# A scale search moved to turned tiles, inside an eight-core Flamingo-style block on Trainium2

## Chip, cores, metric

One Trainium2 chip, one program on 8 NeuronCores, two cores to a batch entry; the cores do not talk to each other. The metric is the device time in microseconds of the slowest core. PE is TensorE, DVE VectorE, ACT ScalarE, POOL GpSimd, SP SyncE.

## Reference

Four gated layers run on x of 4 x 512 x 512, each an attention over the context and a feed-forward network. Only one part matters here, the second layer's network: its two weight matrices (2048 x 512 and 512 x 2048) are quantised in blocks of 64, and every core does that for both matrices in full. The search over scales:

```python
SHRINKS = np.linspace(0.4, 1.0, 16); QMAX = 15; BLOCK = 64
wb = w.reshape(O, I // 64, 64)
base = jnp.maximum(jnp.max(jnp.abs(wb), axis=-1, keepdims=True), 1e-08) / QMAX
for s in SHRINKS:
    scale = base * s
    deq = jnp.clip(jnp.round(wb / scale), -QMAX, QMAX) * scale
    err = jnp.sum((deq - wb) ** 2, axis=-1, keepdims=True)
    upd = err < best_err
    best_err = jnp.where(upd, err, best_err)
    best_scale = jnp.where(upd, scale, best_scale)
deq = jnp.clip(jnp.round(wb / best_scale), -QMAX, QMAX) * best_scale
```

## The kernel before

The weights are laid out as 128 rows of 16384, cut into 16 groups of 1024 (16 blocks of 64 a row). A step of the search is one group with one of 16 shrinks, 256 steps in all. The work is written out as slots: every engine's program calls `search.slots(search.<engine>_slot, ..., count)` at fixed places between the work of the running stage, and slot i does the part of step i minus a lag. All engines run in order and wait by semaphores. Stages end with a barrier of all engines.

A group is prepared by `take_absolute` (ACT), `build_unit` (DVE: the blocks' maxima, base, and the weights in units of 0.04 of it, `ss_unit`), `take_high` (ACT, a float16 half), `take_low` (DVE, the rest) and `stack_part` (four DMAs from ACT's queue that stack the halves' rows for the matmuls). Per step: POOL (`pool_slot`, L288) turns the unit into a rounded, clipped level in uint8, up to `RING` = 6 steps ahead of `differed`; PE (L311, L314) forms level times shrink minus unit in PSUM, with two column groups of 64 for the two halves of the rows, in banks 4 to 7 (6 and 7 in the latent attention); ACT (L358) squares two banks of 512 into `ss_error`; DVE (L394) sums blocks of 64. After 16 steps `choose` (DVE, L443 to L448) takes the best shrink.

The stages around: the opening; the graph attention (`gat_stage`: 8 slots first, then one after each half of a round, 12 rounds for each of two layers); `norm_stage`; the broadcast network (`broadcast_ffn_stage`: after each of eight weight pieces, which ACT and DVE split into a float16 and a bfloat16 half (L1206), 4 slots; then four rounds of a one-row network, in each of which DVE has runs of 3+3, 2 and 8 slots between its waits); the latent weights (`latent_weights_stage`: 59 slots, DVE has no other work); the latent attention (`latent_stage`: 4 slots, then two after each half of a head's round; DVE takes maxima from PSUM (L1669), copies, thresholds (L1769, L1771), normalises (L1678)). When the search has ended, `load_raw`, `round_raw` and `clip_levels` round the weights with the scales found. The fourth layer's parts follow, without the search.

## Time and profile before

| | |
|---|---|
| median of 2 runs | 1282.78 us (1281.51 to 1284.06) |
| the profiled execution | 1279.41 us, span of its slowest core 1277.6 us |
| spans of the cores | 1261.6 to 1277.6 us |
| mean granted PE clock of that core | 0.85 |
| busy: PE, DVE, ACT, POOL | 902.9, 918.0, 665.7, 399.5 us |

All rows are of core 5, the slowest. A row of a stretch has its start and end, its length, then busy us with the count of instructions in brackets for PE, PEld (weight loads), DVE, ACT and POOL, then the granted PE clock as a share of full speed, the busy share of the DMA engines, and GB/s. A group row has line, engine, operation, output<-input with partitions and elements, count | busy us, mean ns of one | idle time of the engine before them, and what ended it. A f32 matmul shows as two records.

### The profile page before, as it was taken

How to read it: one execution, taken by the hardware profiler on the slowest of the kernel's cores; microseconds unless marked ns; L12 is line 12 of the kernel's file. 1: busy time of each engine (PE TensorE's matmuls, PEld its weight loads, DVE VectorE, ACT ScalarE, POOL GpSimd, SP SyncE). 2: the span in 40 equal slices, each digit the busy share in tenths (PEclk: the TensorE clock that was granted, in tenths of full speed). 3: DMA queues.
4: the chain of work that ended last, by engine and by line, in shares of the span. 5: the costliest groups of instructions: out<-in, count | busy, mean ns of one | idle time of the engine just before them, and what ended most of it. 6: DMA issues, size and time to landing. Idle time of an engine off the chain costs nothing. (4 is left out here: it accounts for less than half of the span.)

```text
span 1277.6 us, 15688 instructions; the slowest of 8 cores (1261.6 to 1277.6 us)
## 1 busy us (share of the span) xinstructions
PE 902.9 (71%) x5224; PEld 441.7 (35%) x5224; DVE 918.0 (72%) x1512; ACT 665.7 (52%) x1252; POOL 399.5 (31%) x377
## 2 busy tenths in 40 slices
PE   2777769785435577784798766788765686868947
PEld 1233334332112122221453222435434552326524
DVE  5557783768579489998978669978868796744750
ACT  2567544554456166663677646543465424843521
POOL 3511120210435045551745243300000006942800
PEclk9678778879667788887899889999998896968969
DMA  7200000000642101011861010001130003413500
GB/s 209 62 1 1 26 9 1 26 9 26 190 134 75 56 25 26 26 34 41 278 225 34 30 29 18 1 1 66 66 131 21 1 1 107 141 59 111 157 9 17
DMA packets 27105, 79.14 MB, mean 62 GB/s; under 512 B 4593, under 2 KB 6258, under 8 KB 23058
## 3 DMA queue, kind: packets, MB, share of 16 engines
q1 hardware_dynamic: 20610, 67.38, 16.6%
q10 hardware_dynamic: 6416, 10.76, 3.2%
q8 instruction: 43, 0.70, 0.2%
q14 instruction: 36, 0.29, 0.1%
HBM read 69.20 MB, written 0.52 MB: 55 GB/s over the span
## 5 line engine op out<-in xcount | busy, mean ns | idle before, releaser
L288 POOL TENSOR_SCALAR ss_below<-ss_unit 128x1024 uint8<-128x1024 f32 x256 | 286.0, 1117 | 499.9 <-PE psum L314 423.2
L311 PE MATMUL psum<-ss_stack,ss_minus 128*64 128x512 f16 x1024 | 242.5, 433 | 148.2 <-ACT ss_error L358 117.3
L394 DVE TENSOR_REDUCE ss_errors<-ss_error 128x16 f32<-128x1024 f32 x256 | 298.9, 1211 | 43.3 <-ACT ss_error L358 38.9
L358 ACT ACTIVATE ss_error<-psum 128x512 f32<-128x512 f32 x512 | 272.7, 609 | 70.2 <-PE psum L314 38.8
L314 PE MATMUL psum<-ss_below,ss_add 128*64 128x512 fp8e4 x1024 | 239.5, 425 | 0.0
L311 PEld LDWEIGHTS psum<-ss_stack,ss_minus 128*64 128x64 f16 x1024 | 70.8, 117 | 312.1 <-issue 245.4
L314 PEld LDWEIGHTS psum<-ss_below,ss_add 128*64 128x64 bf16 x1024 | 74.8, 120 | 29.8 <-issue 18.4
L2218 POOL CAST gq_ident<-ident 128x128 f16<-128x128 f32 x1 | 0.3, 289 | 224.2 <-POOLq L64 224.2
L769 PE MATMUL psum<-gat_probs_t,gat_feat 128*64 128x512 f32 (+1 forms) x128 | 55.2, 586 | 12.4 <-ACT gat_sum_t L853 12.4
L925 DVE COPY gat_probs_t<-psum 128x512 f32<-128x512 f32 (+1 forms) x32 | 17.7, 552 | 51.9 <-PE psum L757 51.9
L1769 DVE MAX8 th_top<-th_work 128x8 f32<-128x512 f32 x80 | 54.8, 685 | 0.1
L1771 DVE MATCH_REPLACE8 th_work<-th_top,th_work 128x512 f32<-128x512 f32 x80 | 54.0, 676 | 0.0
L757 PE MATMUL psum<-ident,gat_scores 128*128 128x128 f32 x192 | 32.4, 313 | 26.4 <-DVE gat_probs_t L925 18.4
L2418 DVE TENSOR_REDUCE gq_nmx<-psum 128x1 f32<-128x512 f32 x64 | 41.4, 685 | 12.6 <-PE psum L2271 12.6
L2121 POOL TENSOR_TENSOR w_low<-s_whole,w_high 128x512 bf16<-128x512 f32 x32 | 37.4, 1200 | 37.8 <-ACT w_high L2107 37.8
L845 ACT ACTIVATE gat_probs_t<-psum 128x512 f32<-128x512 f32 (+1 forms) x32 | 15.8, 494 | 48.0 <-PE psum L757 48.0
L2356 ACT ACTIVATE gq_probs_t<-psum 128x512 f32<-128x512 f32 x64 | 36.3, 603 | 8.5 <-PE psum L2282 8.4
L820 ACT ACTIVATE gat_scores<-psum,gat_self 128x512 f32<-128x512 f32 x48 | 29.5, 687 | 18.8 <-PE psum L736 18.8
L757 PEld LDWEIGHTS psum<-ident,gat_scores 128*128 128x128 f32 x192 | 23.8, 158 | 38.5 <-DVE gat_probs_t L925 22.2
L829 ACT ACTIVATE gat_scores<-gat_scores,gat_nmx 128x512 f32<-128x512 f32 x48 | 34.3, 741 | 3.4 <-DVE gat_nmx L912 3.4
L1581 PE MATMUL psum<-lat_probs_t,lat_v_cur 128*128 128x256 f32 x128 | 32.5, 399 | 4.1 <-ACT lat_lat_t L1642 4.1
L769 PEld LDWEIGHTS psum<-gat_probs_t,gat_feat 128*64 128x64 f32 x128 | 20.5, 166 | 42.1 <-issue 38.1
(441 smaller groups left out, 1867.7 us busy)
## 6 DMA issues: line engine op xcount, KB each, us to landing
ss_w<-in_w_quantised SPq DMA_DIRECT2D x16, 512.0 KB, 4.1
ss_stack<-ss_halves ACTq DMA_DIRECT2D x64, 128.0 KB, 2.6
bf_whole<-in_d_w SPq DMA_DIRECT2D x4, 1024.0 KB, 7.9
le_store<-in_d_w SPq DMA_DIRECT2D x4, 1024.0 KB
lw_wq<-in_Wq SPq DMA_DIRECT2D x4, 1024.0 KB, 9.0
out_weights<-in_Wo SPq DMA_DIRECT2D x4, 1024.0 KB, 6.6
ss_w<-in_w_quantised SPq DMA_DIRECT2D x4, 1024.0 KB, 4.9
ss_unit<-in_w_quantised SPq DMA_DIRECT2D x4, 1024.0 KB, 5.9
```

Source lines behind the costliest of these rows:

```text
L288: self.nc.gpsimd.tensor_scalar(self.below[:, n % self.RING, :], self.unit[:, g % self.UNITS, :], -1.0 / (FIRST + s), QMAX, ALU.mult, ALU.a ...
L311: nc.tensor.matmul(acc[half(row), :], self.minus[:], self.stack[:, g % self.UNITS, row, at], start=True, stop=False)
L314: last = nc.tensor.matmul(acc[half(row), :], self.add[:, s, half(row)], self.below[:, n % self.RING, at].bitcast(F8), start=False, stop=True)
L358: self.nc.scalar.activation(self.error[:, n % self.ERRORS, k * 512:(k + 1) * 512], self.psum[:, self.bank_of[2 * n + k], :], ACT.Square, b ...
L394: nc.vector.tensor_reduce(self.errors[:, g % 2, :, s], self.blocks(self.error[:, n % self.ERRORS, :]), AX.X, ALU.add).then_inc(self.summed, 1)
L757: last = nc.tensor.transpose(psum[:, TURNED[m % 2], t * P:(t + 1) * P], scores[:, h % RING, t, m * P:(m + 1) * P], ident[:])
L769: last = nc.tensor.matmul(psum[half, PV, 0:nt * P], feat[:, m, h * FO:(h + 1) * FO], probs_t[:, h % 2, m, 0:nt * P], start=(m == 0), stop= ...
L1769: self.nc.vector.max(self.top[:, t, :], self.work[:, t, :]).then_inc(self.taken, 1)
L1771: self.nc.vector.match_replace(self.work[:, t, :], self.top[:, t, :], self.work[:, t, :], LOWEST).then_inc(self.taken, 1)
L2121: self.nc.gpsimd.tensor_tensor(low, place, high, ALU.subtract).then_inc(self.low_ready, 1)
L2356: nc.scalar.activation(probs_t[:, p % PROBS, 1 - n % 2, n // 2 * 2:n // 2 * 2 + 2, :].rearrange("p m n -> p (m n)"), psum[:, TRANSPOSED + ...
L2418: nc.vector.tensor_reduce(nmx[:, p % 2, t, half:half + 1], psum[:, NATURAL + u % RING, :], AX.X, ALU.max, negate=True).then_inc(maxed, 1)
```

## The change

POOL's level stays (now positive: times 1/(FIRST + s), then min 15). The tiles are turned: PE transposes the scaled weights in eight 128 x 128 blocks, ACT copies them to `ss_unit`, so that the partition dimension is the place in two blocks of 64 and the free dimension is the row. DVE takes the difference in one scalar_tensor_tensor from uint8 level and f32 unit. ACT squares 1024 elements in place. PE sums over the partitions with f32 matmuls against 0/1 columns (`ss_pick`), four per step of 256 columns, in four column groups of 32, accumulating all 16 shrinks in one bank; at a group's end ACT copies the sums, PE turns them back, and `choose` reads them from PSUM. The halves, the stack with its DMAs and `take_low` are gone; banks 6 and 7 are used throughout. Lags: DVE 1, ACT 2, PE 5 slots (before: PE 1, ACT 2, DVE 4).

```diff
-    ADD, SQUARE, SUM = 1, 2, 4
+    DIFFER, SQUARE, SUM = 1, 2, 5
     SLOTS = STEPS + SUM
     RING = 6
-    ERRORS = 5
+    ERRORS = 7
     UNITS = 2
+    ROWS = 32
+    BANK_PAIR = (6, 7)
+    BY_POOL = ()
...
     def load(self, sp, g):
-        wait(sp, self.unit_ready, g - 1)
+        wait(sp, self.turned, 2 * (g - 1))
...
+    def pool_slot(self, pool, i):
+        g, s = self.tile_and_shrink(i)
+        if i < self.STEPS:
+            wait(pool, self.unit_ready, 2 * (g + 1))
+            self.wait_differences(pool, i - self.RING)
+            self.nc.gpsimd.tensor_scalar(self.level[:, i % self.RING, :], self.unit[:, g % self.UNITS, :],
+                                         1.0 / (FIRST + s), QMAX, ALU.mult, ALU.min).then_inc(self.rounds, 1)
...
-            self.nc.gpsimd.tensor_scalar(self.below[:, n % self.RING, :], self.unit[:, g % self.UNITS, :],
-                                         -1.0 / (FIRST + s), QMAX, ALU.mult, ALU.add).then_inc(self.rounds, 1)
...
+    def differ(self, dve, n):
+
+        g, s = self.tile_and_shrink(n)
+        dve.wait_ge(self.rounds, n + 1)
+        wait(dve, self.summed, n - self.ERRORS + 1)
+        self.nc.vector.scalar_tensor_tensor(self.error[:, n % self.ERRORS, :], self.level[:, n % self.RING, :],
+                                            float(FIRST + s), self.unit[:, g % self.UNITS, :],
+                                            ALU.mult, ALU.subtract).then_inc(self.differed[0], 1)
+
+    def turn_unit(self, pe, g, half, bank):
+
+        nc = self.nc
+        pe.wait_ge(self.scaled, g + 1)
+        if half:
+            pe.wait_ge(self.unit_ready, 2 * g + 1)
+        else:
+            wait(pe, self.sums_copied, g - 1)
+        for q in range(4):
+            at = half * 512 + q * P
+            last = nc.tensor.transpose(self.psum[:, bank, q * P:(q + 1) * P], self.wt[:, g % 2, at:at + P],
+                                       self.ident[:])
+        last.then_inc(self.turned, 1)
...
     def pe_slot(self, pe, i):
-        nc, n = self.nc, i - self.ADD
+        g, at = i // SHRINKS, i % SHRINKS
+        if at == 7 and g + 1 < self.GROUPS:
+            self.turn_unit(pe, g + 1, 0, self.bank(g + 1))
+        if at == 10 and g + 1 < self.GROUPS:
+            self.turn_unit(pe, g + 1, 1, self.bank(g + 1))
+        if at == 13 and 1 <= g <= self.GROUPS:
+            self.turn_sums(pe, g - 1)
+        n = i - self.SUM
...
+        pe.wait_ge(self.squared, n + 1)
+        columns = self.error[:, n % self.ERRORS, :].rearrange("p (k q n) -> p q k n", k=2, q=4)
+        for q in range(4):
+            last = self.nc.tensor.matmul(
+                self.sum_place(g, slice(q * self.ROWS, (q + 1) * self.ROWS)),
+                self.pick[:, s, :], columns[:, q], start=(s == 0), stop=(s == SHRINKS - 1))
+        last.then_inc(self.summed, 1)
...
+        if at == 6 and 1 <= g <= self.GROUPS:
+            self.copy_sums(act, g - 1)
+        if at == 8 and g + 1 < self.GROUPS:
+            self.copy_unit(act, g + 1, 0, self.bank(g + 1))
+        if at == 11 and g + 1 < self.GROUPS:
+            self.copy_unit(act, g + 1, 1, self.bank(g + 1))
...
-        wait(act, self.summed, n - self.ERRORS + 1)
-        for k in range(2):
-            act.wait_ge(self.differed, 2 * n + k + 1)
-            self.nc.scalar.activation(self.error[:, n % self.ERRORS, k * 512:(k + 1) * 512],
-                                      self.psum[:, self.bank_of[2 * n + k], :],
-                                      ACT.Square, bias=QMAX * (FIRST + n % SHRINKS)).then_inc(self.squared, 1)
+        self.wait_difference(act, n)
+        error = self.error[:, n % self.ERRORS, :]
+        self.nc.scalar.activation(error, error, ACT.Square).then_inc(self.squared, 1)
...
-            dve.wait_ge(self.squared, 2 * n + 2)
-            nc.vector.tensor_reduce(self.errors[:, g % 2, :, s],
-                                    self.blocks(self.error[:, n % self.ERRORS, :]),
-                                    AX.X, ALU.add).then_inc(self.summed, 1)
+        n = i - self.DIFFER
+        if 0 <= n < self.STEPS and not self.of_pool(n):
+            self.differ(dve, n)
         g, at = i // SHRINKS, i % SHRINKS
         if at == 4 and g + 1 < self.GROUPS:
             self.build_unit(dve, g + 1)
-        if at == 7 and g + 1 < self.GROUPS:
-            self.take_low(dve, g + 1)
-        if at == 12 and 1 <= g <= self.GROUPS:
+        if at == 15 and 1 <= g <= self.GROUPS:
             self.choose(dve, g - 1)
```

`of_pool` is false for every step, as `BY_POOL` is empty; `wait_differences(eng, n)` waits until differences 0 to n are made. `build_unit` now scales `ss_w` in place.

## Rows read from the trace of the kernel before

**Rows 1.** Stretches of the stages with the search; columns in the section above.

```profile
37.00:322.00 285.00, 213.75 (x944) 97.93 (x944) 193.27 (x374) 156.88 (x325) 62.55 (x56) 0.81 0.06 16
330.00:404.00 74.00, 37.21 (x224) 15.47 (x224) 56.63 (x49) 43.66 (x65) 40.05 (x35) 0.69 0.53 171
447.00:590.00 143.00, 108.69 (x836) 38.23 (x838) 124.77 (x175) 88.55 (x166) 66.93 (x63) 0.85 0.12 30
604.00:723.00 119.00, 102.32 (x664) 47.13 (x664) 98.15 (x102) 86.21 (x159) 65.84 (x59) 0.94 0.46 147
760.00:885.00 125.00, 97.19 (x524) 49.17 (x524) 106.92 (x175) 65.47 (x141) 28.56 (x27) 0.99 0.07 22
```

**Rows 2.** The page, costliest groups: the search's own, by line and engine.

```profile
L288 POOL TENSOR_SCALAR ss_below<-ss_unit 128x1024 uint8<-128x1024 f32 x256 | 286.0, 1117 | 499.9 <-PE psum L314 423.2
L311 PE MATMUL psum<-ss_stack,ss_minus 128*64 128x512 f16 x1024 | 242.5, 433 | 148.2 <-ACT ss_error L358 117.3
L394 DVE TENSOR_REDUCE ss_errors<-ss_error 128x16 f32<-128x1024 f32 x256 | 298.9, 1211 | 43.3 <-ACT ss_error L358 38.9
L358 ACT ACTIVATE ss_error<-psum 128x512 f32<-128x512 f32 x512 | 272.7, 609 | 70.2 <-PE psum L314 38.8
```

**Rows 3.** One line's instructions: L288 on GpSimd, min/median/max in ns.

```profile
L288 POOL TENSOR_SCALAR ss_below<-ss_unit x256: 1044/1045/2962, 36.9 to 834.9; 128x1024 uint8<-128x1024 f32 x128
```

**Rows 4.** Timeline, VectorE in three stretches: start, us, engine, line, operation.

```profile
102.37 0.89 DVE L912 TENSOR_SCALAR gat_nmx<-gat_mx 128x4 f32<-128x4 f32 x1
...
609.19 9.10 DVE L394 TENSOR_REDUCE ss_errors<-ss_error 128x16 f32<-128x1024 f32 x8
...
785.03 1.75 DVE L1678 TENSOR_SCALAR lat_probs<-lat_probs,lat_rden 128x512 f32<-128x512 f32 x2
```

**Rows 5.** Timeline: L444 and L445 with GpSimd idle, then beside its passes.

```profile
173.97 0.42 DVE L444 TENSOR_TENSOR ss_errors<-ss_errors,ss_best 128x256 f32<-128x256 f32 x1
174.43 0.42 DVE L445 SCALAR_TENSOR_TENSOR ss_errors<-ss_errors,ss_shrink 128x256 f32<-128x256 f32 x1
...
605.74 4.52 POOL L288 TENSOR_SCALAR ss_below<-ss_unit 128x1024 uint8<-128x1024 f32 x4
...
606.14 0.92 DVE L444 TENSOR_TENSOR ss_errors<-ss_errors,ss_best 128x256 f32<-128x256 f32 x1
607.09 1.14 DVE L445 SCALAR_TENSOR_TENSOR ss_errors<-ss_errors,ss_shrink 128x256 f32<-128x256 f32 x1
```

**Rows 6.** Timeline, start of the latent attention: GpSimd and two-input VectorE instructions.

```profile
736.99 4.83 POOL L288 TENSOR_SCALAR ss_below<-ss_unit 128x1024 uint8<-128x1024 f32 x4
...
738.34 1.14 DVE L1660 TENSOR_TENSOR lat_rot<-lat_rows,lat_tables 128x256 f32<-128x256 f32 x1
739.51 1.41 DVE L1661 TENSOR_TENSOR lat_rows<-lat_rows,lat_tables 128x512 f32<-128x512 f32 x1
```

**Rows 7.** Groups by line and form: nearest kin of what is added or removed.

```profile
L378 DVE TENSOR_TENSOR ss_halves<-ss_unit,ss_halves 128x1024 f16<-128x1024 f32 x16 | 21.5, 1343 | 1.1 <-ACT ss_halves L325 1.1
...
L2004 PE MATMUL psum<-ident,qw_w 128*128 128x128 f32 x128 | 19.5, 300 | 18.0 <-DVE qw_w L1976 10.4 <-DVE w_proj_low L1984 3.9 <-DVE w_fc_low L1984 3.7
...
L1976 DVE SCALAR_TENSOR_TENSOR qw_w<-ss_error,qw_negative 128x2048 f32<-128x2048 int8 x8 | 18.1, 2282 | 0.0
...
L321 ACT ACTIVATE ss_w<-ss_w 128x1024 f32<-128x1024 f32 x16 | 17.0, 1065 | 10.3 <-issue 5.5 <-DMA ss_w<-in_w_quantised 4.8
```

**Rows 8.** Timeline of PE: matmuls in four column groups, and in two.

```profile
448.41 0.64 PE L1138 MATMUL psum<-bf_d_low,bf_turned_parts 128*32 128x512 bf16 x4
...
648.29 1.08 PE L1398 MATMUL psum<-lw_wq,lw_small 128*64 128x512 f32 x4
649.20 0.39 PE L311 MATMUL psum<-ss_stack,ss_minus 128*64 128x512 f16 x2
649.41 0.39 PE L314 MATMUL psum<-ss_below,ss_add 128*64 128x512 fp8e4 x2
```

**Rows 9.** Stretch with the four column groups; its clock follows the engines.

```profile
448.00:451.00 3.00, 2.99 (x32) 1.09 (x32) 2.19 (x2) 0.00 (x0) 0.00 (x0) 0.50 0.00 0
```

More of the change, by code:

```diff
@@ L270, in sp_slot @@
             self.load(sp, 2)
-        if at == 6 and g + 3 < self.GROUPS:
+        if at == 12 and g + 3 < self.GROUPS:
             self.load(sp, g + 3)
@@ new lines, in differ_pool @@
+    def differ_pool(self, pool, n):
+        nc = self.nc
+        g, s = self.tile_and_shrink(n)
+        error = self.error[:, n % self.ERRORS, :]
+        pool.wait_ge(self.rounds, n + 1)
+        wait(pool, self.summed, n - self.ERRORS + 1)
+        nc.gpsimd.tensor_scalar(error, self.level[:, n % self.RING, :], float(FIRST + s), None,
+                                ALU.mult).then_inc(self.multiplied, 1)
+        pool.wait_ge(self.multiplied, self.differences(n, True))
+        nc.gpsimd.tensor_tensor(error, error, self.unit[:, g % self.UNITS, :],
+                                ALU.subtract).then_inc(self.differed[1], 1)
@@ new lines, in turn_sums, with bank, sum_place @@
+    def turn_sums(self, pe, g):
+        pe.wait_ge(self.sums_copied, g + 1)
+        pe.wait_ge(self.unit_ready, 2 * min(g + 3, self.GROUPS))
+        for k in range(2):
+            last = self.nc.tensor.transpose(self.psum[:, self.bank(g), k * P:(k + 1) * P],
+                                            self.sums[:, k * P:(k + 1) * P], self.ident[:])
+        last.then_inc(self.sums_turned, 1)
+    def bank(self, g):
+        return self.BANK_PAIR[g % 2]
+    def sum_place(self, g, rows=slice(0, P)):
+        return self.psum[rows, self.bank(g), 0:self.GL // 4]
@@ L296, in pe_slot @@
         if n == 0:
-            pe.wait_ge(self.consts, 1)
-            pe.wait_ge(self.minus_ready, 1)
-        pe.wait_ge(self.stacked, 64 * (g + 1))
-        pe.wait_ge(self.rounds, n + 1)
-        for k in range(2):
-            at = slice(k * 512, (k + 1) * 512)
-            u = 2 * n + k
-            bank = self.bank_of[u] = self.banks[u % len(self.banks)]
-            acc = self.psum[:, bank, :]
-            if bank in self.users:
-                pe.wait_ge(self.squared, self.users[bank] + 1)
-            self.users[bank] = u
-            half = lambda row: slice(row * ROWS, (row + 1) * ROWS)
-            for row in range(2):
-                nc.tensor.matmul(acc[half(row), :], self.minus[:], self.stack[:, g % self.UNITS, row, at],
-                                 start=True, stop=False)
-            for row in range(2):
-                last = nc.tensor.matmul(acc[half(row), :], self.add[:, s, half(row)],
-                                        self.below[:, n % self.RING, at].bitcast(F8), start=False, stop=True)
-            last.then_inc(self.differed, 1)
+            pe.wait_ge(self.consts, 3)
+        if s == 0:
+            wait(pe, self.chosen, g - 1)
+            pe.wait_ge(self.unit_ready, 2 * (g + 1))
+        pe.wait_ge(self.squared, n + 1)
[5 more added lines that the diff above has]
+        last.then_inc(self.summed, 1)
     def take_absolute(self, act, g):
@@ L321, in take_absolute, with copy_unit, copy_sums @@
         self.nc.scalar.activation(wt, wt, ACT.Abs).then_inc(self.absolute, 1)
[L323 to L340 removed]
+    def copy_unit(self, act, g, half, bank):
+        act.wait_ge(self.turned, 2 * g + half + 1)
+        self.wait_differences(act, (g - 1) * SHRINKS - 1)
+        self.nc.scalar.activation(self.unit[:, g % self.UNITS, half * 512:(half + 1) * 512], self.psum[:, bank, :],
+                                  ACT.Copy).then_inc(self.unit_ready, 1)
+    def copy_sums(self, act, g):
+        act.wait_ge(self.summed, (g + 1) * SHRINKS)
+        wait(act, self.sums_turned, g)
+        self.nc.scalar.activation(self.sums[:], self.sum_place(g),
+                                  ACT.Copy).then_inc(self.sums_copied, 1)
     def act_slot(self, act, i):
@@ L539, in _ @@
             def _(pe):
+                pe.wait_ge(ident_in, 16)
+                for half in range(2):
+                    search.turn_unit(pe, 0, half, half)
                 thresholds.similarities(pe, graph, psum)
@@ L546, in _ @@
                 search.take_absolute(act, 0)
-                search.take_high(act, 0)
-                search.stack_part(act, 0, 0)
-                search.stack_part(act, 1, 0)
+                for half in range(2):
+                    search.copy_unit(act, 0, half, half)
                 act.wait_ge(var_ready, 1)
```

122 lines of the change are left out of this document (47 added, 75 removed).

## Prediction

> **What bounds the kernel now.** I read the stretches of the stages first [rows 1]. The search takes 256 steps (16 groups of 16 shrinks) as slots inside four stages: the graph attention (37 to 322 us, 56 slots), the broadcast network (32 slots in 330 to 404, 64 in 447 to 590), the latent weights (604 to 723, 59 slots) and the latent attention (to 885, the rest). In each, look at which engine has the least idle time. VectorE has it in 330 to 404 (56.6 of 74), in 447 to 590 (124.8 of 143) and in 760 to 885 (106.9 of 125); in 604 to 723 PE (102.3), VectorE (98.2) and ScalarE (86.2 of 119) are close; in the graph stage PE leads (213.8 of 285). Then the groups of instructions [rows 2]: per step GpSimd has one pass, PE eight matmuls, ScalarE two squares of 0.61 us, VectorE one reduction of 1.21. GpSimd waits 423 us for PE, so it is never the bound; PE waits 117 us for ScalarE's squares, which must free its banks. GpSimd's pass is 1.045 us in the median but reaches 2.96 [rows 3]: something holds it. So, last, what it and VectorE do to each other, as the change swaps a VectorE instruction with one tensor input for one with two. Reductions do not notice GpSimd: eight of them come every (9.10 - 1.21) / 7 = 1.13 us in a stretch that it fills [rows 4]. Instructions with two inputs in SBUF do notice. L445 takes 0.42 us with GpSimd idle and ends 0.46 after L444; with GpSimd running it takes 1.14 and ends 1.17 after L444 [rows 5]. L1661, on 512 elements, ends 1.44 us after L1660 [rows 6]. A one-input pass from SBUF to SBUF suffers too: L912 takes 0.89 us for four elements, and two L1678 take 1.75 [rows 4]. So the two engines take turns, pass by pass.
>
> The Trainium skill warns of just this (GPSIMD Engine Reference, § 8 Key points: GpSimd shares its SBUF interfaces with VectorE and contends with instructions in a 2-port mode or with two SBUF inputs); the trace agrees, and the rule speaks against the change.
>
> **The change, part by part.** (1) VectorE's step. The reduction (1.21 us) becomes a scalar_tensor_tensor over 1024 elements from uint8 and f32. Its own time: L1976, int8 with f32 on 2048 elements, takes 2.28 [rows 7], and 256 elements take 0.42 [rows 5], so 1.04 ns an element and 1.22 us for 1024: no dearer alone. In turn with GpSimd: the cycles of 1.17 us at 256 and 1.44 at 512 [rows 5, 6] grow by 1.05 ns an element, so 1.98 us at 1024. Against 1.13 that is 0.85 us a stalled step. Bounds: 0.71 us (1.17 - 0.46, the nearest measured difference) and 1.045 (a whole pass). I take 0.85, since both larger cycles lie on its line. It can't be below nothing, since the pass alone is no shorter than the reduction.
>
> The Trainium skill has a rule that would go further (Vector Engine (DVE) Microarchitecture Reference, § 7 Points that are easy to get wrong: a scalar_tensor_tensor with two non-bf16 SBUF sources has its throughput halved). L1976 has two such sources at 1.04 ns an element; the trace speaks against it, and it stands below as a rival.
>
> (2) How often. GpSimd runs up to RING = 6 levels ahead, and each finished difference releases one pass. In a run of k differences in a row I take it that the second starts before the released pass does, each later one stands behind one, and what follows the run stands behind one more if it is of the sensitive kind: k - 1 stalls. Passes that fall on reductions, on reads of PSUM or on VectorE's idle time cost nothing; build_unit and choose hold some 2 such a group.
> - Graph stage, start: 7 differences while GpSimd fills its ring, 6 x 0.85 = 5, and 3 more steps than before at this point (the pipeline is shorter) 3 x 1.13 = 3: +8. In the rounds each difference stands alone: L934 now stalls behind it, L912 no longer: nothing. PE's share (4) gives back about 8. Sum 0.
> - 330 to 404: 8 runs of 4: 24 stalls less 4 covered = 20 x 0.85 = 17; take_low is gone for two groups (1.34 each [rows 7]), -2. VectorE's waits for ScalarE behind the first absorb about 2: +13.
> - 447 to 590: a round of the network has runs of 6, 2 and 8: 13 stalls less 2 covered = 11 x 0.85 = 9.4, take_low -1.3: 8.1 a round, 32 in four. VectorE is idle 18 of 143 us; I let a third absorb it: +27.
> - 604 to 723: VectorE has nothing but the search, so all 59 are one run, less 9 covered: 50 x 0.85 = 42, less 3.7 x 1.34 = 5: 98 + 37 = 135 us of work against 119 of stage: +17 with little idle left.
> - 730 on: 4 differences at the start (+2), then pairs. One pair a head is followed by maxima from PSUM (free), the other by L1678: 1.5 stalls x 10 heads x 0.85 = 13, less 3 for take_low; half hidden in the first part by PE's relief: +9. Sum +11.
>
> (3) ScalarE. One square of 1024 in place for two of 512 from PSUM. L321, 1024 in place, takes 1.065 [rows 7]; two squares keep it busy 272.7 / 256 = 1.065 [rows 2]: nothing. take_high (1.05 a group) goes, two copies of 512 and one of 256 come, 0.6 + 0.6 + 0.4: +0.5 us a group, hidden by its idle time everywhere; uncovered it would be 8 us in all.
>
> (4) PE. Eight matmuls of 512 columns, two at a time in two column groups (L311's half of them 242.5 us, 0.95 a step with their ends [rows 2], L314's as much), become four f32 matmuls of 256 columns in four groups. Two f32 matmuls of 512 in two groups have the next matmul start 649.20 - 648.29 = 0.91 us later, though the row lists four records for them [rows 8]; four 16-bit ones in four 32-column groups are through in 0.64 us [rows 8] at a granted clock of 0.50, the lower level of 1.2 GHz [rows 9]. So four f32 of half the length should take about 0.45 at full clock if the four overlap, 1.8 if none do. I take 0.5, nearest to L1398. At full clock the eight take 4 x 0.21 = 0.85, a pair every 649.41 - 649.20 [rows 8]. PE saves some 0.35 us a step, twice that at the low clock; transposes cost it 10 x 0.3 = 3 us a group (L2004: 19.5 us for 64 transposes [rows 7]), 0.2 a step. The waits of PE for squares (117 us) go too, since it now stands three slots behind ScalarE. Where PE isn't last, this buys nothing; it buys 8 us in the graph stage (16 rounds x 2 steps, a quarter us each).
>
> (5) The DMAs of ss_stack (64 of them) and their waits go; a new unit must be turned and copied by ACT's slot 11 before GpSimd, 6 ahead, may start the next group at about slot 10. That costs GpSimd one or two slots of its lead of 6: nothing. If that lead were gone, about a us a group. The opening's memsets and transposes lie beside the inputs' loads: nothing, or 1 us.
>
> **Sum.** 0 + 13 + 27 + 17 + 11 = +68 us. The profiled execution took 1279.4 us (span 1277.6), 3.4 under the median of 1282.8. 1279.4 + 68 = 1347; on the median's footing 1351. I say 1350.
>
> **The rivals.** *Covered*: the stalls happen but fall into VectorE's idle time. It has 17 + 18 + 21 + 18 us of it in the four stretches; 8 + 15 + 32 + 37 + 12 = 104 us of added work less 74 is +30, less 10 for PE: 1300. For it: waits in one engine move with the others. Against: in 447 to 590 VectorE's work is one chain between waits. It decides if the extra work per network round stays under 4.5 us. *Released*: PE's 117 us of waits and 90 us or more of matmuls were on the path through the rounds, and VectorE's stalls are rare because its passes and GpSimd's fall side by side. A quarter of the 207 us is 52, less 15 of stalls: 1246. For it: the graph stage has PE in front. Against: 0.85 us per stall comes from measured cycles. It decides if fewer than a quarter of the differences meet a pass. *Clock*: PE works less and its granted clock falls; in 330 to 404, with PE busy 50%, it is 0.69, in 760 to 885, at 78%, it is 0.99 [rows 1]. At 0.7 in the last two search stages PE's own work of some 60 us each grows by 25 each, on top of the stalls, of which VectorE hides 15: 1350 + 35 = 1385. *No overlap*: the four f32 matmuls run one after another, 1.8 us a step. In 604 to 723 PE would need 102 - 59 x 0.85 + 59 x 1.8 = 158 us, +39 in place of +17; in the graph stage its 213.8 us grow by 56 x 0.95 = 53, of which I count 40: 1410. It decides from about 1.1 us a step, where PE passes VectorE. *Half rate*: with a uint8 input beside f32 VectorE runs at half its rate, for which only the int8 of L1976 is against: 1024 x 1.04 ns = 1.07 us more on 256 steps, of which four fifths count, +219: 1570. This is what the Trainium skill's rule on two non-bf16 sources (same page as in (1)) would do here. Half rate and no overlap are also how the change could fail to do what it says.
>
> **How the numbers follow.** Chances: the forecast 0.62, covered 0.14, released 0.12, clock 0.06, no overlap 0.04, half rate 0.02. The predicted time is the forecast's, 1350. Its own spread: at 0.71 a stall and more absorbed it falls to about 1325, at 1.045 and nothing absorbed it rises to 1395. The range is 1290 to 1400: it leaves out released, no overlap and half rate (0.18). About 2% (1257 to 1308) is what a measurement of this kernel tells from no change. Slower: 0.62 + 0.06 + 0.04 + 0.02, less 0.02 for the forecast's low end, 0.72; the same 0.16; faster 0.12.
>
> **What would show it.** In the profile after, the differences' mean should be 1.7 to 2.0 us where runs are long (604 to 723) against a minimum of 1.22, GpSimd's pass should rise over 1.5 us on average, and VectorE should be busy nearly all of 604 to 723, which should last some 135 us. 447 to 590 should last about 170. ScalarE's square should be 1.06. PE's search work should fall under 1 us a step, with no wait for squares. I am wrong if differences stay at 1.2 to 1.3 us on average, if VectorE shows waits for GpSimd's level instead, or if the rounds of the graph stage shorten by more than 1 us each.

## The result, and the profile after

The changed kernel takes 1707.68 us (median of 11 runs, 1702.84 to 1734.89) against 1281.4 (10 runs): ratio 1.334, 95% interval 1.3306 to 1.3375. That is 426 us slower. Ratios and intervals here leave out executions in which the cores of a die ran longer at a lower granted clock; medians and ranges keep them. I had forecast 1350 with a range to 1400, so the sign was right and the prediction wrong: most of the loss comes from something that it did not price.

The page after, of the slowest core: busy time of each engine, then the rows of GpSimd, of PE's clock, and the groups that answer to [rows 2].

```profile
span 1705.4 us, 15524 instructions; the slowest of 8 cores (1695.3 to 1705.4 us)
...
PE 928.4 (54%) x5384; PEld 440.1 (26%) x5384; DVE 927.6 (54%) x1495; ACT 669.6 (39%) x1028; POOL 1222.9 (72%) x364
...
POOL 1996758479999999997999999899990000086440
PEclk8567887755567655656556566566778978878888
...
L300 POOL TENSOR_SCALAR ss_level<-ss_unit 128x1024 uint8<-128x1024 f32 x256 | 1118.4, 4369 | 128.2 <-POOLq L63 53.9
L324 DVE SCALAR_TENSOR_TENSOR ss_error<-ss_level,ss_unit 128x1024 f32<-128x1024 uint8 x256 | 332.3, 1305 | 496.8 <-POOL ss_level L300 482.6
L415 ACT ACTIVATE ss_error<-ss_error 128x1024 f32<-128x1024 f32 x256 | 269.3, 1057 | 556.7 <-DVE ss_error L324 547.8
L377 PE MATMUL psum<-ss_error,ss_pick 128*32 128x256 f32 x2048 | 219.2, 534 | 270.3 <-ACT ss_error L415 241.9
```

VectorE, ScalarE and PE are as busy as before within 26 us each, in a span that is 428 us longer. Only GpSimd has changed: 1222.9 us against 399.5, and its busy digits are nearly all 9 from the second quarter to the end of the search. Read the last column of the four groups as a chain: PE waits for ScalarE, ScalarE for VectorE, VectorE for GpSimd's level (483 us), and GpSimd hardly for anyone. In [rows 2] it was the other way round: GpSimd waited 423 us for PE. Its pass went from a mean of 1.117 us to 4.369.

GpSimd's line L300 in the profile after (minimum, median, maximum of one in ns), to set beside [rows 3]:

```profile
L300 POOL TENSOR_SCALAR ss_level<-ss_unit x256: 3624/4663/4717, 38.7 to 1277.0; 128x1024 uint8<-128x1024 f32 x128
```

The shape and the types are those of before. What differs is the pair of operations: multiply then add before (L288), multiply then min after (L300). Not one of the 256 passes is under 3.62 us, which speaks against contention, as that should leave some short; the first experiment tests it.

The timeline after, early in the latent weights, shows a step:

```profile
809.90 26.30 POOL L300 TENSOR_SCALAR ss_level<-ss_unit 128x1024 uint8<-128x1024 f32 x6 [9.46 <-POOLq L63]
...
818.30 1.23 DVE L324 SCALAR_TENSOR_TENSOR ss_error<-ss_level,ss_unit 128x1024 f32<-128x1024 uint8 x1 [3.52 <-POOL ss_level L300]
819.56 1.06 ACT L415 ACTIVATE ss_error<-ss_error 128x1024 f32<-128x1024 f32 x1 [3.69 <-DVE ss_error L324]
...
820.67 1.08 PE L377 MATMUL psum<-ss_error,ss_pick 128*32 128x256 f32 x8 [4.11 <-ACT ss_error L415]
...
823.05 1.23 DVE L324 SCALAR_TENSOR_TENSOR ss_error<-ss_level,ss_unit 128x1024 f32<-128x1024 uint8 x1 [3.52 <-POOL ss_level L300]
```

One step every 823.05 - 818.30 = 4.75 us: one GpSimd pass. The whole search in one stretch after, columns as in [rows 1]:

```profile
37.00:1286.00 1249.00, 601.36 (x3408) 243.87 (x3409) 639.97 (x937) 470.38 (x666) 1119.10 (x259) 0.64 0.09 29
```

GpSimd is busy in 1119 of 1249 us; no other engine passes 640. The granted clock is 0.64 where it was 0.69 to 0.99 [rows 1], with PE idle more than half of the time; that is no cause of the loss, since PE itself waits (241.9 us for ScalarE's squares).

Stage by stage, in us, between the first instructions of each stage in the profiled executions, for three kernels (the second is the first experiment below):

| | before | turned, add | after |
|---|---|---|---|
| opening and graph attention | 330.1 | 328.8 | 350.7 |
| broadcast network | 274.4 | 303.0 | 459.1 |
| latent weights | 125.7 | 145.5 | 282.4 |
| latent attention | 233.9 | 233.1 | 298.6 |
| the rest, without search | 313.5 | 313.2 | 314.6 |

### The profile page after: what moved, and what is told of

Read it like the earlier page. It is cut to its first block and busy times, and to the rows that moved or that the text cites. A ratio compares the mean times of both kernels' runs of the same rounds, so it can differ in the third digit from the quotient of the medians.

```text
span 1705.4 us, 15524 instructions; the slowest of 8 cores (1695.3 to 1705.4 us)
## 1 busy us (share of the span) xinstructions
PE 928.4 (54%) x5384; PEld 440.1 (26%) x5384; DVE 927.6 (54%) x1495; ACT 669.6 (39%) x1028; POOL 1222.9 (72%) x364
## 5 line engine op out<-in xcount | busy, mean ns | idle before, releaser
L300 POOL TENSOR_SCALAR ss_level<-ss_unit 128x1024 uint8<-128x1024 f32 x256 | 1118.4, 4369 | 128.2 <-POOLq L63 53.9
L324 DVE SCALAR_TENSOR_TENSOR ss_error<-ss_level,ss_unit 128x1024 f32<-128x1024 uint8 x256 | 332.3, 1305 | 496.8 <-POOL ss_level L300 482.6
L415 ACT ACTIVATE ss_error<-ss_error 128x1024 f32<-128x1024 f32 x256 | 269.3, 1057 | 556.7 <-DVE ss_error L324 547.8
L377 PE MATMUL psum<-ss_error,ss_pick 128*32 128x256 f32 x2048 | 219.2, 534 | 270.3 <-ACT ss_error L415 241.9
L377 PEld LDWEIGHTS psum<-ss_error,ss_pick 128*32 128x32 f32 x2048 | 55.4, 132 | 421.8 <-ACT ss_error L415 297.6
L338 PE MATMUL psum<-ident,ss_w 128*128 128x128 f32 x128 | 30.1, 380 | 145.9 <-DVE ss_w L427 82.2
L338 PEld LDWEIGHTS psum<-ident,ss_w 128*128 128x128 f32 x128 | 19.7, 190 | 169.7 <-issue 90.8
L1605 PE MATMUL psum<-lat_k_cur,lat_q_cur 64*128 64x512 f32 x64 | 26.6, 915 | 43.9 <-ACT lat_probs L1655 43.9
L1635 PE MATMUL psum<-out_weights,lat_lat_t 128*128 128x512 f32 x64 | 33.2, 666 | 16.5 <-DVE x_own L1745 13.7
L346 PE MATMUL psum<-ident,ss_sums 128*128 128x128 f32 x32 | 9.0, 377 | 50.6 <-ACT ss_unit L391 50.5
```

What stands on the lines that cost most here:

```text
L300: self.nc.gpsimd.tensor_scalar(self.level[:, i % self.RING, :], self.unit[:, g % self.UNITS, :], 1.0 / (FIRST + s), QMAX, ALU.mult, ALU.mi ...
L324: self.nc.vector.scalar_tensor_tensor(self.error[:, n % self.ERRORS, :], self.level[:, n % self.RING, :], float(FIRST + s), self.unit[:, g ...
L338: last = nc.tensor.transpose(self.psum[:, bank, q * P:(q + 1) * P], self.wt[:, g % 2, at:at + P], self.ident[:])
L377: last = self.nc.tensor.matmul(self.sum_place(g, slice(q * self.ROWS, (q + 1) * self.ROWS)), self.pick[:, s, :], columns[:, q], start=(s = ...
L415: self.nc.scalar.activation(error, error, ACT.Square).then_inc(self.squared, 1)
```

## The experiments

### 1. The pass by itself, in both kernels

Two theories stood at the start: GpSimd's pair of operations is slow in itself; or its pass is fast and VectorE's new two-input difference holds it. Three kernels tell them apart. The first keeps the whole change but makes the level as before, as 15 - level, with the sign and the constant put right later:

```diff
-                                         1.0 / (FIRST + s), QMAX, ALU.mult, ALU.min).then_inc(self.rounds, 1)
+                                         -1.0 / (FIRST + s), QMAX, ALU.mult, ALU.add).then_inc(self.rounds, 1)
...
-                                            float(FIRST + s), self.unit[:, g % self.UNITS, :],
+                                            -float(FIRST + s), self.unit[:, g % self.UNITS, :],
...
-        self.nc.scalar.activation(error, error, ACT.Square).then_inc(self.squared, 1)
+        self.nc.scalar.activation(error, error, ACT.Square,
+                                  bias=QMAX * (FIRST + n % SHRINKS)).then_inc(self.squared, 1)
```

> The changed kernel with one thing put back: GpSimd forms 15 minus the level by multiply and add, as the kernel before does, in place of multiply and min; VectorE multiplies by minus the shrink, and the offset comes back as the bias of the square. Everything else of the change stays. Theory 1 (the operation): GpSimd's pass of 4.37 us comes from the pair multiply, min itself; then the pass falls to 1.1 to 1.9 us, VectorE's differences rise to 1.7 to 2.0 us where runs are long, and the kernel takes what was forecast for the change, 1320 to 1395 us. Theory 2 (the port): the pass is long because VectorE's two-input difference of each step holds it back; then the pass stays above 4 us and the time near 1700 us.

Measured: 1325.34 us against 1282.81, ratio 1.0326 (1.027 to 1.0381), inside the range that I gave. 382 of the 426 us are gone with one pair of operations. The groups of this kernel:

```profile
L300 POOL TENSOR_SCALAR ss_level<-ss_unit 128x1024 uint8<-128x1024 f32 x256 | 418.1, 1633 | 428.7 <-DVE ss_error L324 320.4
L324 DVE SCALAR_TENSOR_TENSOR ss_error<-ss_level,ss_unit 128x1024 f32<-128x1024 uint8 x256 | 394.3, 1587 | 29.6 <-PE psum L377 12.7
L415 ACT ACTIVATE ss_error<-ss_error 128x1024 f32<-128x1024 f32 x256 | 269.3, 1058 | 192.7 <-DVE ss_error L324 182.9
```

GpSimd waits for VectorE again (320 us), and VectorE has 29.6 us of idle time before its differences: the picture that I had predicted for the change.

The second puts the new pair into the kernel before, and nothing else (the level's sign is carried by PE's constants):

```diff
-            last = nc.gpsimd.tensor_scalar(self.add[:, s, :], self.ident[:], -SUBNORMAL * (FIRST + s), None, ALU.mult)
+            last = nc.gpsimd.tensor_scalar(self.add[:, s, :], self.ident[:], SUBNORMAL * (FIRST + s), None, ALU.mult)
...
-                                         -1.0 / (FIRST + s), QMAX, ALU.mult, ALU.add).then_inc(self.rounds, 1)
+                                         1.0 / (FIRST + s), QMAX, ALU.mult, ALU.min).then_inc(self.rounds, 1)
...
-                                      ACT.Square, bias=QMAX * (FIRST + n % SHRINKS)).then_inc(self.squared, 1)
+                                      ACT.Square).then_inc(self.squared, 1)
```

> The kernel before with one thing changed: GpSimd forms the level by multiply and min, as the changed kernel does (signs of the matmul constants and the bias go with it). VectorE keeps its reductions with one input. Theory 1 (the operation): the pass takes about 3.6 us, the shortest of the changed kernel, in place of 1.045; GpSimd becomes the bound of the search, 256 x 3.6 = 922 us, and the search ends some 200 us later: 1450 to 1530 us. Theory 2 (the port): reductions hold nothing back, the pass stays at 1.05 to 1.12 us and the time at 1281 us.

Measured: 1559.97 us against 1282.81, ratio 1.2139 (1.2082 to 1.2196), above the range that I gave. Nothing is turned here, VectorE reduces as before, and yet the kernel is 277 us slower. Two of its groups:

```profile
L288 POOL TENSOR_SCALAR ss_below<-ss_unit 128x1024 uint8<-128x1024 f32 x256 | 933.8, 3648 | 153.4 <-PE psum L314 94.8
...
L394 DVE TENSOR_REDUCE ss_errors<-ss_error 128x16 f32<-128x1024 f32 x256 | 303.3, 1213 | 194.0 <-ACT ss_error L358 189.6
```

The mean is 3.648 us with reductions beside it, 4.369 with differences: (4.369 - 3.648) x 256 = 185 us more of GpSimd's time, which covers the 148 us between 1559.97 and 1707.68. So both theories hold something. The pair is the larger part in either order: 277 of 426 us when it comes first, 382 when it comes on top of the turned tiles.

The third adds a measuring stage at the end of the kernel before: single passes of GpSimd with VectorE idle, then six passes of each pair beside twelve differences of VectorE.

```diff
+                    for _ in range(2):
+                        done(ts(b8[:], bs[:], -0.1, QMAX, ALU.mult, ALU.add))
+                        done(ts(b8[:], bs[:], 0.1, QMAX, ALU.mult, ALU.min))
+                        done(ts(bf[:], bs[:], -0.1, QMAX, ALU.mult, ALU.add))
+                        done(ts(bf[:], bs[:], 0.1, QMAX, ALU.mult, ALU.min))
+                        done(ts(b8[:], bs[:], 0.1, None, ALU.mult))
+                        done(ts(b8[:], bs[:], QMAX, None, ALU.min))
+                        done(ts(b8[:], bs[:], 0.1, QMAX, ALU.mult, ALU.max))
+                        done(ts(b8[:], bs[:], 0.5, QMAX, ALU.add, ALU.min))
+                        done(ts(b8[:], bs[:], QMAX, 0.1, ALU.min, ALU.mult))
+                        done(ts(b8[:], bs[:], 0.1, 1.0, ALU.mult, ALU.subtract))
...
+                        for _ in range(12):
+                            nc.vector.scalar_tensor_tensor(dc[:], da[:], 10.0, db[:], ALU.mult, ALU.subtract).then_inc(dsem, 1)
```

> The kernel before with a block of its own behind the last stage: GpSimd alone runs pairs of operations on 128 x 1024 f32 to uint8 and to f32, and on 512 and 256 columns; then six passes of multiply, add and six of multiply, min, each beside twelve two-input differences of VectorE (uint8 and f32 to f32). Only the durations count. Theory 1: with GpSimd alone, multiply, min takes 3.6 us and multiply, add 1.05; the difference goes with the length (about 2.5 ns a column). Theory 2: alone both take 1.05, and only beside VectorE's differences is min above 4. For the port: beside multiply, add I expect a difference of 1.9 to 2.0 us in turns; beside multiply, min one of 1.22 with 0.85 more now and then, and passes of 4.7.

The kernel with this stage took 1394.19 us in one run; only the rows of the stage matter.

The timeline of GpSimd in this stage, VectorE idle; lines L2930 to L2939 are the ten passes above, in their order:

```profile
1307.95 1.04 POOL L2930 TENSOR_SCALAR bench_u<-bench_src 128x1024 uint8<-128x1024 f32 x1
1309.08 3.62 POOL L2931 TENSOR_SCALAR bench_u<-bench_src 128x1024 uint8<-128x1024 f32 x1
1312.79 1.04 POOL L2932 TENSOR_SCALAR bench_f<-bench_src 128x1024 f32<-128x1024 f32 x1
1313.91 3.62 POOL L2933 TENSOR_SCALAR bench_f<-bench_src 128x1024 f32<-128x1024 f32 x1
1317.62 2.77 POOL L2934 TENSOR_SCALAR bench_u<-bench_src 128x1024 uint8<-128x1024 f32 x1
1320.47 2.77 POOL L2935 TENSOR_SCALAR bench_u<-bench_src 128x1024 uint8<-128x1024 f32 x1
1323.33 3.63 POOL L2936 TENSOR_SCALAR bench_u<-bench_src 128x1024 uint8<-128x1024 f32 x1
...
1334.48 3.64 POOL L2939 TENSOR_SCALAR bench_u<-bench_src 128x1024 uint8<-128x1024 f32 x1
```

Multiply then add takes 1.04 us; multiply then min 3.62, whatever the type of the output; multiply alone or min alone 2.77; multiply then max, add then min, min then multiply, and even multiply then subtract 3.63 to 3.64. One pair of those tried is fast, and the kernel before used it. On 512 columns the slow pair took 1.92 us, on 256 it took 1.06.

The same stage's timeline with both engines at work:

```profile
1342.37 10.92 POOL L2946 TENSOR_SCALAR bench_u<-bench_src 128x1024 uint8<-128x1024 f32 x6
1342.40 19.51 DVE L2961 SCALAR_TENSOR_TENSOR bench_dve_out<-bench_dve_in 128x1024 f32<-128x1024 uint8 x12 [67.34 <-POOL bench_f L2944]
...
1362.21 25.30 POOL L2950 TENSOR_SCALAR bench_u<-bench_src 128x1024 uint8<-128x1024 f32 x6
1362.24 18.09 DVE L2961 SCALAR_TENSOR_TENSOR bench_dve_out<-bench_dve_in 128x1024 f32<-128x1024 uint8 x12 [0.33 <-POOL bench_f L2948]
```

and GpSimd's two groups, minimum, median and maximum in ns, first and last start:

```profile
L2946 POOL TENSOR_SCALAR bench_u<-bench_src x6: 1045/1892/1893, 1342.4 to 1351.4; 128x1024 uint8<-128x1024 f32 x6
...
L2950 POOL TENSOR_SCALAR bench_u<-bench_src x6: 3624/4410/4412, 1362.2 to 1383.9; 128x1024 uint8<-128x1024 f32 x6
```

A fast pass (multiply then add, L2946) has a median of 1.892 us beside differences. Five starts span 9.0 us, of which the first pass, ahead of the first difference, and the gap behind it are 1.1; the other four give a cycle of 7.9 / 4 = 1.975 us, which is the 1.98 that the prediction drew out of [rows 5, 6]. Beside slow passes (L2950, median 4.41) twelve differences take 18.09 us, 1.5 each where 1.22 is their own time. They are not held alike: some start just behind the start of a pass and take 1.94 to 2.08 us, most take 1.22 to 1.23. A slow pass holds VectorE little, but VectorE lengthens it by 0.8 us.

### 2. What the stalls cost once the pass is fast

Now the first experiment's kernel (turned, add) is the base. Its 42 us over before should be the turn-taking. Two kernels shorten GpSimd's pass to 512 and to 32 of the 1024 columns; the other columns keep a constant level, so the scales found are not the right ones.

```diff
+        nc.gpsimd.memset(self.level[:].rearrange("p r n -> p (r n)"), 15)
...
-            self.nc.gpsimd.tensor_scalar(self.level[:, i % self.RING, :], self.unit[:, g % self.UNITS, :],
+            self.nc.gpsimd.tensor_scalar(self.level[:, i % self.RING, 0:512], self.unit[:, g % self.UNITS, 0:512],
```

> e1_add with GpSimd's pass on 512 of 1024 columns (left out: the levels of the other half, which stay at a constant). e1_add lost its 43 us almost all in the broadcast network (+29) and the latent weights (+20). Theory 1 (turns): that is VectorE standing behind GpSimd's passes, and a pass of half the length holds it half as long (0.62 us alone in place of 1.04): the mean difference falls from 1.59 to about 1.4 us, the loss about halves, 1298 to 1308 us. Theory 2 (the rest of the change: transposes, copies, f32 sums, PE's granted clock down from 0.85 to 0.77): no change, 1320 to 1330 us.

> e1_add with GpSimd's pass on 32 of 1024 columns (left out: nearly all levels, which stay at a constant). Theory 1 (turns): the differences take 1.22 to 1.25 us, the broadcast network and the latent weights are back at 274 and 126 us or below, and the kernel takes 1260 to 1285 us; what is under 1281 is what the change would be worth without the shared interface. Theory 2 (the rest of the change): it stays above 1310 us.

Measured: 1256.45 and 1218.78 us against 1280.02, ratios 0.98 (0.9763 to 0.9837) and 0.9513 (0.9484 to 0.9542). Both are well below what I expected (1298 to 1308 and 1260 to 1285). With 32 columns VectorE's difference is clean:

```profile
L325 DVE SCALAR_TENSOR_TENSOR ss_error<-ss_level,ss_unit 128x1024 f32<-128x1024 uint8 x256 | 300.8, 1222 | 23.6 <-POOL ss_level L301 11.9
L301 POOL TENSOR_SCALAR ss_level<-ss_unit 128x32 uint8<-128x32 f32 x256 | 181.5, 709 | 555.6 <-DVE ss_error L325 424.9
```

Its mean is 1.222 us where it was 1.587: the stalls were 256 x 0.365 = 93 us of VectorE's time, 110 stalls at 0.85 (the prediction counted 6 + 20 + 44 + 50 + 15 = 135). The passes hold other instructions of VectorE too: its whole busy time falls from 984.6 us (turned, add) to 868.5, by 116 us. The time falls by 106.6, so some nine tenths of that had been on the path. And the kernel with the short pass is 61 us faster than the kernel before, which the prediction had only as the rival *released*. The 61 us need not all be due to the turned tiles. The kernel before has full passes that hold VectorE as well (its L445 took 0.42 us with GpSimd idle and 1.14 beside it [rows 5]), and the short pass frees such instructions too (16 of L445's kind take 6.8 us in all there, 13.2 before): VectorE is busy 49.5 us less than in the kernel before (918.0), of which `take_low` is 21.5. The kernel before was not run with a short pass, so the shares are not known.

### 3. Moving the conflict away

Half or a quarter of the levels by ScalarE in place of GpSimd (every second, every fourth step):

```diff
+    BY_ACT = (1, 3, 5, 7, 9, 11, 13, 15)
...
+        self.nc.scalar.activation(self.level[:, n % self.RING, :], self.unit[:, g % self.UNITS, :], ACT.Relu,
+                                  scale=-1.0 / (FIRST + s), bias=QMAX).then_inc(self.rounds[1], 1)
```

> e1_add with every second level made by ScalarE (Relu with scale and bias, uint8 out) in place of GpSimd; the whole computation is kept. Theory 1 (turns): half of the stalls go, 1298 to 1310 us, if ScalarE can take 128 x 1.06 = 136 us more; in the latent weights it would be busy some 117 of 126 us, so there the gain may be lost. Theory 2: ScalarE's added work shows and nothing is won, 1325 to 1350 us.

> e1_add with every fourth level made by ScalarE in place of GpSimd; the whole computation is kept. Theory 1 (turns): a quarter of the stalls go and ScalarE has room for 68 us more everywhere: 1308 to 1318 us. Theory 2: 1325 us or a few more.

Measured: 1287.79 and 1311.69 us against 1280.02, ratios 1.0066 (1.0036 to 1.0097) and 1.0247 (1.0218 to 1.0275). The first is below the range that I expected (1298 to 1310), the second inside it; neither is faster than the kernel before. The difference's mean falls from 1.587 to 1.383 and 1.497 us. Fewer passes, fewer stalls, and ScalarE's added 1.06 us each take back less than that.

The other way keeps every pass and takes one of VectorE's inputs out of SBUF: PE's transposes of groups 2, 4, ..., 12 go to banks 4 and 5 and VectorE reads its unit there (GpSimd still gets ScalarE's copy):

```diff
+    HELD = (2, 4, 6, 8, 10, 12)
...
+        unit = self.unit[:, g % self.UNITS, :]
+        if self.held(g):
+            unit = self.psum[:, 4:6, :].rearrange("p b n -> p (b n)")
```

> e1_add, but for the groups 2, 4, 6, 8, 10 and 12 the turned unit stays in PSUM banks 4 and 5, and VectorE's difference reads it there; ScalarE's copy to SBUF for GpSimd stays. The whole computation is kept. Each of these 96 differences then has one input in SBUF and one in PSUM. Theory 1 (the shared SBUF interface): they take 1.22 us whatever GpSimd does; about 48 of them lie in the broadcast network and 32 in the latent weights, so some 22 + 22 us of stalls go: 1275 to 1290 us. Theory 2 (the two engines disturb each other in any case, through the uint8 tile or the semaphores): the differences of these groups still take up to 1.9 us, and the time stays at 1325 us.

Measured: 1268.02 us against 1280.92, ratio 0.989 (0.9858 to 0.9922), below the 1275 to 1290 that I expected and 57 us below its base. It is the first full computation here that is faster than the kernel before, by 1.1%. VectorE's two forms in this kernel, by their inputs:

```profile
L334 DVE SCALAR_TENSOR_TENSOR ss_error<-ss_level,ss_unit 128x1024 f32<-128x1024 uint8 x160 | 237.9, 1528 | 23.8 <-POOL ss_level L307 15.2
...
L334 DVE SCALAR_TENSOR_TENSOR ss_error<-ss_level,psum 128x1024 f32<-128x1024 uint8 x96 | 111.7, 1214 | 0.2
```

and the second of them in the list of one line's instructions, minimum, median and maximum:

```profile
L334 DVE SCALAR_TENSOR_TENSOR ss_error<-ss_level,psum x96: 1204/1214/1223, 211.1 to 703.9; 128x1024 f32<-128x1024 uint8 x96
```

The same instruction beside the same passes: 1.528 us in the mean with both inputs in SBUF, 1.214 and never over 1.223 with one in PSUM. So it is the second SBUF input that lets GpSimd hold it. That both engines read the same tile is not the reason: in the measuring stage above they read different tiles, and the differences were held all the same.

Both ways together, ScalarE making half and then three quarters of the levels of the groups that are not held:

```diff
-        return n % SHRINKS in self.BY_ACT
+        return not self.held(n // SHRINKS) and n % SHRINKS in self.BY_ACT
```

> e8_psum_unit, and in the other ten groups ScalarE makes every second level, as in e6_act_half. The whole computation is kept. Theory 1: the remaining stalls halve, some 20 to 25 us more, and ScalarE has room: 1250 to 1265 us, faster than both kernels. Theory 2 (ScalarE's added 80 us count): 1275 us or above.

> e9_psum_act with three of four levels of the ten groups on ScalarE. The whole computation is kept. If stalls are still what counts, 1240 to 1255 us; if ScalarE, which then has 2.1 us of work on most of these steps, becomes the bound of those groups, no better than e9_psum_act.

Measured: 1264.23 and 1266.95 us against 1280.92, ratios 0.9862 (0.983 to 0.9894) and 0.9887 (0.9853 to 0.9922). The first is the fastest full computation of the study, but its interval overlaps that of the kernel with PSUM alone. The third quarter of the levels would have brought 1240 to 1255 us if stalls still counted; it gives nothing. VectorE's differences with both inputs in SBUF do shrink, from 215.3 to 204.0 us in all, but its waits for levels before them grow from 28.5 to 44.1. Here the stalls are no longer what counts.

### 4. Where the turned kernel's own gain comes from

The short pass left 61 us of gain over before. Two kernels take parts of the old work out of the kernel before. One drops PE's four matmuls a step that subtract the unit (so the squares are not of the differences):

```diff
-            for row in range(2):
-                nc.tensor.matmul(acc[half(row), :], self.minus[:], self.stack[:, g % self.UNITS, row, at],
-                                 start=True, stop=False)
...
-                                        self.below[:, n % self.RING, at].bitcast(F8), start=False, stop=True)
+                                        self.below[:, n % self.RING, at].bitcast(F8), start=True, stop=True)
```

> The kernel before without the four matmuls a step that subtract the unit (left out: the unit in the difference); everything else, its waits, banks, DMAs and lags, stays. It asks where the 60 us come from by which e5_short_pass is faster than the kernel before. Theory 1 (PE's time was on the path; the change cut it): 1235 to 1260 us. Theory 2 (what helped is the looser coupling: no bank to wait for, no stack by DMA, no take_low): 1270 to 1282 us.

Measured: 1287.41 us against 1280.92, ratio 1.0032 (0.9997 to 1.0067), slightly above the range of the second theory. The group of the matmuls that are left:

```profile
L311 PE MATMUL psum<-ss_below,ss_add 128*64 128x512 fp8e4 x1024 | 235.0, 505 | 176.8 <-ACT ss_error L355 149.7
```

PE's part of the search falls from 242.5 + 239.5 us to 235.0, and the kernel is no faster. But each matmul left takes 505 ns where L314 took 425 before, and the core's granted clock fell from 0.85 to 0.77 over the run. So the run tells what less PE work brings together with the lower clock, and not what it would bring alone. The turned kernel with the short pass has a lower clock than before too, 0.80.

The other drops `take_low` and its two DMAs a group from the third group on; later groups use the low halves of the first two, so their scales are slightly wrong:

```diff
-        if at == 10 and g + 1 < self.GROUPS:
+        if at == 10 and g + 1 < 2:
             self.stack_part(act, 1, g + 1)
...
-        if at == 7 and g + 1 < self.GROUPS:
+        if at == 7 and g + 1 < 2:
             self.take_low(dve, g + 1)
```

> The kernel before, with the low halves of the unit (VectorE's take_low, the two DMAs that stack it, and PE's wait for them) made for the first two groups only; later groups use those two groups' low halves, so their scales are found from slightly wrong units. Theory 1 (the 60 us that the turned kernel gains once its passes are short come from VectorE's own time on the path): 14 x 1.34 = 19 us of VectorE go, most of them in stretches where it has least idle time, and the median falls by 12 to 19 us, to about 1262 to 1270, in the broadcast network and the latent weights above all. Theory 2 (they come from PE no longer standing between GpSimd and ScalarE, one slot apart): VectorE's time alone buys little, PE's waits for squares stay near 117 us, and the median falls by 6 us or less, to 1275 or more.

Measured: 1281.95 us against 1280.9, ratio 1.0007 (0.9982 to 1.0031). The 19 us of VectorE buy nothing that shows. Its waits are where they were; the group of PE's first matmuls in this kernel:

```profile
L311 PE MATMUL psum<-ss_stack,ss_minus 128*64 128x512 f16 x1024 | 240.9, 430 | 145.9 <-ACT ss_error L358 114.0
```

PE still waits 114 us for ScalarE's squares (117.3 in [rows 2]). So `take_low` by itself explains nothing of the 61 us in the kernel before, and less PE work brings nothing net of its lower clock. What is left, besides the held instructions of VectorE named above, is the order: before, PE, ScalarE and VectorE follow one another within four slots and through PSUM banks that must come free; after, PE stands last, five slots on, and no one waits for a bank at each step. No run loosened or tightened the order alone or shortened the pass in the kernel before, so this stays open.

## Why the prediction was wrong, step by step

**The step that failed** is in "What bounds the kernel now": "GpSimd waits 423 us for PE, so it is never the bound". I read GpSimd's rate from [rows 3], 1.045 us, and carried it into the changed kernel, though the diff gives its instruction another pair of operations. The edit from add to min has no term in the sum and no rival. It cost 382 us of 426. With a row for it the same method would have done: a pass of 3.62 us, lengthened by 0.85 in turn with a difference, makes 256 x 4.47 = 1144 us; GpSimd's idle time at the ends of stages and groups (128 us in the profile after) brings the search to 1272, against 1249 measured and 848 before. No row of before gives the 3.62, but rows of before warn of it. Multiply then add stands there at two more lengths, and one row has another operation, a multiply alone:

```profile
L280 POOL TENSOR_SCALAR ss_add<-ident 128x128 bf16<-128x128 f32 x16 | 9.3, 580 | 0.7
L2113 POOL TENSOR_SCALAR down_high<-s_whole 128x512 f16<-128x512 f32 x12 | 7.4, 618 | 5.5 <-DMA s_whole<-in_moe_down 5.4
L2113 POOL TENSOR_SCALAR gate_high<-s_whole 128x1536 f16<-128x1536 f32 x4 | 5.9, 1470 | 0.8 <-DMA s_whole<-in_moe_gate 0.8
```

L2113 gives multiply then add (1470 - 618) / 1024 = 0.83 ns a column and 0.19 us apart from the length, so 0.30 us for 128 columns. L280 takes 0.58 us for them. With the same 0.19 that is 3.0 ns a column, an estimate of 3.3 us for 1024, just the time a step had. The upper bound for the new pair should have come from this row. The Trainium skill says of GpSimd's elementwise work that one-input instructions run at roughly line rate (GPSIMD Engine Reference, § 4.1 Engine selection). Multiply then add does, at 1.04 us for 1024; the seven other forms tried here, all with one input, take 2.7 to 3.5 times that, and the measurement decides.

**(1) The stall.** Right in mechanism and size: a cycle of 1.975 us measured, 1.98 predicted; difference alone 1.22; a maximum of 2.10 in the profile after. The rival *half rate*, which added 1.07 us to each difference, does not hold on any run.

**(2) How often.** The turned kernel with the old pair is what I had in mind, and the table above holds it to the terms:

| | predicted | measured |
|---|---|---|
| graph attention | 0 | -1 |
| broadcast network | +40 | +29 |
| latent weights | +17 | +20 |
| latent attention | +11 | -1 |
| sum | +68 | +46 |

Its 1325 us lie inside my range and at the low end of the forecast's own spread. In the latent weights 59 differences of 1.81 us fill the stage, as predicted. In the other stages I charged the stalls about rightly and gave too little for what the change relieves. The short pass shows the two apart, from the kernel before: stalls +4, +47, +40, +15 by stage, sum 106 (my own count was 104 with `take_low` already taken off, 119 without), and relief -6, -18, -20, -16, sum 60. I had 23 us of relief, 8 by PE in the graph stage and 15 by the loss of `take_low`; the last experiment shows no gain from `take_low` in the kernel before. Where the rest of the relief comes from is open, as said above. *Covered* was false in its reason, since only about a tenth of what the passes cost VectorE was absorbed; *released* has up to 60 us for it, which the stalls outweighed.

**(3) ScalarE.** Right: 1.057 us a square, two before at 1.065.

**(4) PE.** Two steps' sums in short stretches of the profile after, columns as in [rows 1]:

```profile
815.00:817.00 2.00, 0.64 (x8) 0.16 (x8) 0.00 (x0) 0.88 (x1) 2.00 (x1) 1.00 0.99 256
820.00:822.50 2.50, 1.08 (x8) 0.20 (x8) 0.00 (x0) 0.62 (x1) 2.50 (x1) 0.50 0.94 331
```

Four matmuls take 0.64 us at a granted clock of 1.00 (2.4 GHz) and 1.08 at 0.50 (1.2 GHz), where I took 0.5. They do overlap, and 0.64 is less than VectorE's 1.22, so the difference decided nothing. *No overlap* falls. The clock did fall, to a mean of 0.77 in the turned kernel with add, from 0.85, as *clock* said, and yet that kernel stayed under my forecast.

**(5) The lead of GpSimd** over a group's change was to cost nothing. It did so with the fast pass; all of VectorE's 12.1 us of waits for a level in the turned kernel with add lie before 45 us, at the start of the search. With the slow pass there is no lead at all, and GpSimd waited for a unit once, for 1.6 us.

**What would show it.** "I am wrong if ... VectorE shows waits for GpSimd's level instead": that is what the profile after shows. The same test would have caught the fault in advance, had I asked how slow a pass must be for it: 848 us of search over 256 steps leave 3.3 us a step, and GpSimd's pass took only 1.12 of them before.

## What to carry to other kernels

When a diff changes an instruction's operations, types or shape, it is a new instruction and needs a term of its own, even on an engine that waits two thirds of its time: work out from what duration that engine would become the bound, and whether a row excludes it. On GpSimd write a one-input pass as multiply then add wherever a change of sign or of constant allows it; of the eight forms tried here it is the only fast one. Where VectorE must read two tensors beside a busy GpSimd, put one of them in PSUM.

## What the runs showed of the hardware

GpSimd's tensor_scalar on 128 x 1024 f32 takes 1.04 us for multiply then add, 2.77 for a single multiply or min, and 3.62 to 3.64 for every other pair tried, multiply then subtract among them. A single operation is slower than the fast pair. The output type (uint8 or f32) makes no difference to the two pairs tried with both, multiply then add and multiply then min.

VectorE and GpSimd take turns at a fast pass, 1.975 us for both at 1024 elements. At a slow pass they are no longer even: VectorE loses 0.3 us a difference on average (18.09 / 12 against 1.22), or up to 2.10 - 1.22 = 0.88 where a difference starts just behind the start of a pass, while GpSimd's pass grows from 3.62 to 4.41, and to 4.66 in the changed kernel. A difference with one input in PSUM is not held at all (1.204 to 1.223 us, 96 of them).
